# Sums for the last norm gathered group by group in the gelu stage, spectra fetched back by column group, rows joined in PSUM or on VectorE

## The chip, the cores and the metric

One core of a Trainium2 chip. The metric is the device time of one execution in microseconds. TensorE (PE), VectorE (DVE), ScalarE (ACT), GpSimd (POOL) and the queue of SyncE (SP) run side by side and wait for one another by semaphores; each takes its instructions in order.

## What is computed

Two layers on x of 4 x 32 images of 128 x 128 pixels, float32. Layer 0 is a group norm and a Fourier neural operator block with attention; its last part, which the change touches, is this, for each of the 128 images:

```python
def _fno_layer(x, conv_w, skip_w, oh, ow, inner_norm=False, act=False):
    skip = jnp.einsum('bixy,oi->boxy', x, skip_w)
...
    xf = _spectral_conv(x, conv_w, oh, ow)
    if inner_norm:
        xf = _inorm(xf)
    y = xf + skip
    if act:
        y = jax.nn.gelu(y, approximate=False)
...
a = _inorm(p + xa, attn_w, attn_b)
an = _inorm(a, norm2_w, norm2_b)
m = _fno_layer(an, m0cw, m0sw, H, W, inner_norm=True, act=True)
m = _fno_layer(m, m1cw, m1sw, H, W, inner_norm=True, act=False)
out = _inorm(m, mon_w, mon_b) + a
```

So two variances per image are wanted before the rows can be formed: that of the convolution's output, and that of its sum with the skip. In the frequency domain they are an energy (the sum of squared products of spectrum and weights) and a cross term (products with the spectrum itself). Layer 1 is a group norm and a spectral convolution with 32 x 32 x 128 x 65 complex weights.

## The kernel before

The kernel is a row of blocks (p1 to p8), each with its own semaphores and a barrier at its end. Blocks p5 (lines 1450 to 1643) and p6 (lines 1647 to 1788) are touched. NGRP = 16 groups of GI = 8 images go through p5, in NB = 4 batches of GPB = 4 groups; KW = 33 columns and KH = 64 rows of complex numbers are the low frequencies.

**p5, the gelu stage.** One step of each queue per group g, written out in the order of `body(b)`; `lagged(b, u, k, f)` runs f for the group k steps behind.
- SP (L1484): `load` brings the mixed images of a group into one of four buffers `mg`, once `scale` has used it; all loads of a batch stand together, then the planes of the second convolution's weights (L1498, 2 MB), and `hidden_back(b)` (L1493), which waits for the four stores of a batch and fetches the batch's spectra from DRAM, turned so that an image lies on a partition (`yt`).
- GpSimd (L1506): `stage` (L1510) copies the group's columns out of `tt`; `store` (L1512) two steps behind writes the group's spectrum `yo` to DRAM `ys`. At its end it waits for all stores.
- TensorE (L1528): `inverse_h` (L1434), `forward_h` of the group before (L1534), `inverse_w` (L1442) into `pi`, `forward_w` of the group before (L1541, L1542).
- ScalarE (L1560): `rows_back` (L1565, `pz` to `zs`), `forward_copy` of the group before (L1572, L1573), `gelu` (L1584) with a Square of its result (L1587), `sines_copy` of the group before (L1579).
- VectorE (L1600): `scale` (L1609, `mg` by `c1b`, both in SBUF), `sum_squares` of the group before (L1620), `add` (L1615, adds `pi` from PSUM), `copy_out` of the group before (L1628 to L1630, forms `yo`).

`add` sets free `pi` and starts `gelu`; `forward_h` needs gelu's result; `copy_out` needs `sines`. At the end one matmul (L1557) sums the squares over the partitions into `pq`, and a small operation (L1643) takes them.

**p6, the last norm.** `product` (L1155) multiplies a group of columns (COLS: 8, 8, 8 and 9 of the 33) of the spectra by the weight planes, in five VectorE operations. After each group ScalarE sums its squares (L1173), and VectorE its products with `yt` (L1757). Column 0 is made symmetric by two matmuls (L1683, L1685). Then the first root (L1763) gives the convolution's scale r, the second (L1769) that of the sum. `rows_ready` (L1776) joins r times the products and the attention's spectrum `pa`, which ScalarE has scaled (L1712); PE transposes each column (L1693), ScalarE copies chunks of four columns into `tt` (L1728), and a matmul with a diagonal matrix (L1697) spreads the factor of each image over the partitions as `c1b` (L1788), for p7. In p4 (L1257) rows are joined in the way that the change brings to p6: a matmul with a diagonal matrix in the place of the transpose's identity.

## Time and profile before

| | us |
|---|---|
| median of 3 runs | 1037.12 |
| lowest, highest | 1036.88, 1043.51 |
| profiled execution, its time | 1038.12 |
| its span | 1036.1 |
| its mean granted TensorE clock | 0.906 |
| PE, DVE, ACT, POOL busy | 794.1, 678.6, 404.9, 319.8 |

The span is from the first to the last instruction of one execution; the time holds about 2 us around it. Times in rows are counted from the span's start. In the rows, PEclk is the share of TensorE's full clock that was granted; of two instructions of one engine the second may begin before the first one's end, as they overlap in the engine. In brackets stands the idle time before an instruction and what ended it. A group's row gives count, busy us, mean ns of one, and the idle us before them.

### The profile page before, as it was taken

Reading aid. Unit: us, or ns where it says so; the run is one execution under the profiler, and the core shown is the slowest. Engines: PE = TensorE matmul, PEld = TensorE weight load, DVE = VectorE, ACT = ScalarE, POOL = GpSimd, SP = SyncE. Lnnn points to the kernel's source line nnn. Section 1 sums busy time; section 2 is a strip of 40 time slices with the busy share of each in tenths; the row PEclk is TensorE's granted clock in tenths of the full one; section 3 lists DMA queues with packets and bytes.
Section 4 is the critical chain, followed back from the end, with each engine's and each line's share of the span. In section 5 each row is a group of like instructions: output and inputs, shape, how many; then the busy total and the mean of one; then the engine's idle time right before and its main releaser. Section 6 shows DMA issues by size and latency. Waiting matters only on the chain. (4 is left out here: it accounts for less than half of the span.)

```text
span 1036.1 us, 37298 instructions
## 1 busy us (share of the span) xinstructions
PE 794.1 (77%) x16311; PEld 588.6 (57%) x16311; DVE 678.6 (65%) x1451; ACT 404.9 (39%) x919; POOL 319.8 (31%) x201
## 2 busy tenths in 40 slices
PE   0499496999999837999913999468777777876897
PEld 0366242222222316888703999457777777776786
DVE  4898499788888784566658999745555555553122
ACT  0199352222232353556533566333333333331121
POOL 0022376899999701111100000322222232210000
PEclk9999697999999958999955999888989899898899
DMA  9566643666555320544131576589999999998687
GB/s 367 111 189 175 139 88 108 245 219 187 180 181 187 91 59 23 171 119 118 40 75 40 165 198 174 115 188 243 289 286 287 285 285 281 286 283 179 191 242 221
DMA packets 284673, 189.45 MB, mean 183 GB/s; under 512 B 29396, under 2 KB 275893, under 8 KB 283381
## 3 DMA queue, kind: packets, MB, share of 16 engines
q1 hardware_dynamic: 207411, 139.95, 50.1%
q10 hardware_dynamic: 75138, 44.14, 16.9%
q0 software_dynamic: 2048, 4.36, 2.0%
q8 instruction: 46, 0.75, 0.3%
q14 instruction: 30, 0.25, 0.1%
HBM read 154.50 MB, written 33.07 MB: 181 GB/s over the span
## 5 line engine op out<-in xcount | busy, mean ns | idle before, releaser
L2089 PE MATMUL po<-pa,room 128*32 128x16 f32 x8320 | 146.6, 219 | 67.8 <-DMA room<-_L_conv_weight_imag_dram 49.4
L2089 PEld LDWEIGHTS po<-pa,room 128*32 128x32 f32 x8320 | 144.2, 162 | 75.4 <-issue 67.3
L1050 POOL TENSOR_TENSOR q<-lead 128x1536 f32<-128x1536 f32 (+1 forms) x49 | 163.5, 3368 | 17.5 <-PE acc L1087 15.1
L1133 DVE TENSOR_TENSOR q<-pw,lead 128x1536 f32<-128x1536 f32 (+1 forms) x84 | 139.0, 1703 | 15.2 <-PE acc L1087 11.9
L2042 POOL COPY cols<-y 128x512 f32<-128x512 f32 x32 | 36.8, 1151 | 325.9 <-PE px L2076 184.4
L1087 PE MATMUL acc<-q,pt 128*32 128x384 f32 (+1 forms) x1080 | 101.4, 487 | 11.8 <-DVE q L1133 11.8
L2230 DVE TENSOR_TENSOR osl<-po,neg 128x128 f32<-128x128 f32 x64 | 18.4, 288 | 132.2 <-ACT neg L2163 132.2
L2163 ACT ACTIVATE neg<-po 128x272 f32<-128x272 f32 x32 | 12.7, 398 | 179.1 <-issue 165.4
L2076 PE MATMUL px<-wbat,cols 128*32 128x130 f32 x2176 | 76.8, 293 | 3.4 <-DVE wbat L2201 3.0
L1087 PEld LDWEIGHTS acc<-q,pt 128*32 128x32 f32 x1080 | 27.7, 109 | 83.1 <-issue 54.6
L1434 PE MATMUL pz<-eh,ts 128*33 128x128 f32 x1024 | 66.2, 284 | 6.0 <-DMA ph<-const_ph_dram 3.7
L2076 PEld LDWEIGHTS px<-wbat,cols 128*32 128x32 f32 x2176 | 66.9, 119 | 4.3 <-DVE wbat L2201 3.1
L1442 PE MATMUL pi<-cw,zs 97*128 97x128 f32 x512 | 64.1, 278 | 2.7 <-ACT zs L1565 1.4
L1434 PEld LDWEIGHTS pz<-eh,ts 128*33 128x33 f32 x1024 | 58.3, 142 | 13.8 <-issue 8.0
L997 ACT ACTIVATE ms<-pm,vec 128x512 f32<-128x512 f32 x32 | 22.0, 689 | 106.5 <-PE pm L990 103.0
L1442 PEld LDWEIGHTS pi<-cw,zs 97*128 97x128 f32 x512 | 59.6, 192 | 5.4 <-ACT zs L1565 3.4
L2255 DVE TENSOR_TENSOR yall<-yall,po 128x1024 f32 (+1 forms) x16 | 19.5, 1222 | 56.4 <-PE po L2117 56.4
L2212 DVE COPY pa<-px 32x260 f32<-32x260 f32 x128 | 49.6, 424 | 5.0 <-PE px L2076 3.6
L2152 ACT ACTIVATE pa<-px 32x260 f32<-32x260 f32 x128 | 41.2, 369 | 8.8 <-PE px L2076 7.9
L960 DVE TENSOR_TENSOR room<-gt,pw 128x1408 f32<-128x1408 f32 (+1 forms) x26 | 42.0, 1671 | 2.8 <-PE psc L893 2.2
L392 POOL DMA_DIRECT2D xs<-xst x16 | 14.1, 880 | 93.9 <-ACT xst L426 93.9
L1515 POOL DMA_DIRECT2D ys<-yo x16 | 13.2, 826 | 94.9 <-DVE yo L1630 92.3
(341 smaller groups left out, 1544.8 us busy)
## 6 DMA issues: line engine op xcount, KB each, us to landing
room<-_L_conv_weight_real_dram ACTq DMA_DIRECT2D x32, 520.0 KB, 8.6
room<-_L_conv_weight_imag_dram ACTq DMA_DIRECT2D x32, 520.0 KB, 11.3
room<-_L_conv_weight_real_dram SPq DMA_DIRECT2D x32, 520.0 KB, 6.4
room<-_L_conv_weight_imag_dram SPq DMA_DIRECT2D x32, 520.0 KB, 9.7
lead<-xns SPq DMA_DIRECT2D x64, 192.0 KB, 3.0
lead<-wv SPq DMA_DIRECT2D x16, 576.0 KB, 6.0
yall<-in_x_dram SPq DMA_DIRECT2D x4, 2048.0 KB, 14.5
xd<-in_x_dram SPq DMA_DIRECT2D x16, 512.0 KB, 4.2
```

The costliest lines, as they stand in the source:

```text
L960: V.tensor_tensor(z[:, j % 2, :, 0:nd], bc(bc(w, 1, NB), 3, NT), bc(xx, 2, nd), ALU.mult).then_inc(s_z, 1)
L997: nc.scalar.activation(ms[:, u], pm[u][:, :], ACT.Identity, bias=v1("cbeta")).then_inc(s_mc, 1)
L1050: nc.gpsimd.tensor_tensor(q2[:, t % 2, :, :, 0:m], bc(weights(blk, n), 2, NB), spectra(blk), ALU.mult).then_inc(s_qp, 1)
L1087: e = nc.tensor.matmul(acc[u][rows, 0:3 * m].rearrange("p (r m) -> p r m", r=3), pt[:, k, rows], qk[:, :, b, 0:m], start=(k == order[0]), ...
L1133: V.tensor_tensor(q1[:, t % 2, :, :, 0:m], bc(pw[t % 4][:, 0:3 * m].rearrange("p (r m) -> p r m", r=3), 2, NB), spectra(blk), ALU.mult).th ...
L1434: m = nc.tensor.matmul(pz[64 * v:64 * v + KW, 128 * i:128 * i + 128], ts[:, u % 2, :, i], eh[:, 128 * v:128 * v + 128], start=True, stop=True)
L1442: m = nc.tensor.matmul(pi[:, 128 * i:128 * i + 128], zs[0:KP, u % 2, i, :], cw[:, :], start=True, stop=True)
L2042: nc.gpsimd.tensor_copy(cols[:, u, 0:2], near if c_ < NCHK - 1 else y1v[:, 0:64:63])
L2076: m = nc.tensor.matmul(px[u][g:g + 32, o:o + 2 * KWF], cols[:, u, q if p == 0 else 3 - q, s, 32 * b:32 * b + 32], wbat[:, b, at:at + 2 * K ...
L2089: e = nc.tensor.matmul(po[u][32 * g:32 * g + 32, 512 * q + 16 * m:512 * q + 16 * m + 16], wsl[u][:, :, q * KWF + KWF - 1 - kw], xsl[u][:, ...
L2152: act.activation(re[:, b].rearrange("i q c w -> i q (c w)"), src[:, b].rearrange("i q c w -> i q (c w)"), ACT.Copy)
L2212: V.tensor_copy(re[:, b].rearrange("i q c w -> i q (c w)"), src[:, b].rearrange("i q c w -> i q (c w)"))
```

## The change

- In p5 the spectrum's squares are taken by group: ScalarE squares `yo` two steps behind (`square`), GpSimd multiplies the squares by two tables three steps behind (`weigh`, in the place of its stores), VectorE sums each over its 64 rows four steps behind (`sum_energies`, between `sum_squares` and `add`, from the second batch on). The last group has a form of its own (`sum_last`). Two more matmuls of one column sum over the partitions, with the weight 1 or 2 of each column. VectorE forms the two tables once, from the weight planes, after the first `copy_out` (`energy_weights`); they lie in `fh` and `bmean`, which are not used any more.
- SP issues the stores, in step order with the loads; `yo` has two buffers instead of four. `hidden_back` fetches each batch's spectra in four column groups with a semaphore each.
- In p6 all sums of squares and cross products go. Both variances come from the sums of p5, the first root is asked for at the start, and the second one's result is taken after the first product. The products come in five parts (8, 8, 4, 8 and 5 columns). For the first three parts (20 columns) PE joins: two matmuls with diagonal matrices into the same PSUM region, one for `pa`, one for the products. For the last 13 columns VectorE joins, and PE transposes. The mean goes in by a matmul of its own. PSUM has six banks for the chunks instead of four.

```diff
-                def load(b):
-                    for u in range(GPB):
...
-                        sp.dma_start(mg[:, u], mixr[:, bass.ds(g * GI, GI), :]).then_inc(s_mg[u], 16)
+                def load(g):
+                    wait(sp, s_m5, g + 1 - GPB)
+                    sp.dma_start(mg[:, g % GPB], mixr[:, bass.ds(g * GI, GI), :]).then_inc(s_mg[g % GPB], 16)
+                def store(g):
+                    sp.wait_ge(s_e2, g + 1)
+                    sp.dma_start(ys[g * GI:g * GI + GI].rearrange("i m k -> m i k"), yo[:, g % 2]).then_inc(s_yo[g % 2], 16)
                 def hidden_back(b):
                     for q in s_yo:
-                        sp.wait_ge(q, 16 * (b + 1))
-                    sp.dma_start(yt[32 * b:32 * b + 32].rearrange("p w r h -> p (w r h)"), ys[32 * b:32 * b + 32].rearrange("i m k -> i (m k)")).then_inc(s_yt, 16)
...
+                        sp.wait_ge(q, 16 * (GPB // 2) * (b + 1))
+                    for (lo, hi), q in zip(COLS, s_yt):
+                        sp.dma_start(yt[32 * b:32 * b + 32, lo:hi].rearrange("p w r h -> p (w r h)"),
+                                     ys[32 * b:32 * b + 32, 2 * lo:2 * hi].rearrange("i m k -> i (m k)")).then_inc(q, 16)
+                for r in range(2):
+                    sp.dma_start(tab[:, r], bass.AP(mpl.tensor, 2 * M2 + r * M2, [[KH, KW], [0, 2], [1, KH]])).then_inc(s_tb, 16)
+                sp.dma_start(mw[:, :], c["mw"]).then_inc(s_tb, 16)
+                for t in range(NGRP + 2):
+                    if t + GPB < NGRP:
+                        load(t + GPB)
+                    if t == 1:
+                        sp.dma_start(room[:, 2 * M2:4 * M2], bass.AP(mpl.tensor, 2 * M2, [[0, 128], [1, 2 * M2]])).then_inc(s_m1, 16)
+                    if t >= 2:
+                        store(t - 2)
+                        if (t - 1) % GPB == 0:
+                            hidden_back((t - 1) // GPB - 1)
...
-                def store(b, u):
-                    g = GPB * b + u
-                    pool.wait_ge(s_e2, g + 1)
-                    pool.dma_start(ys[bass.ds(g * GI, GI)].rearrange("i m k -> m i k"), yo[:, u]).then_inc(s_yo[u], 16)
+                def weigh(b, u):
+                    g = GPB * b + u
+                    pool.wait_ge(s_yq, g + 1)
+                    if g == 0:
+                        pool.wait_ge(s_wt5, 1)
+                    wait(pool, s_ws, g - 1)
+                    v = yq[:, u % 2]
+                    nc.gpsimd.tensor_tensor(ye[:, u % 2], v, bc(wgt[:, 0], 1, GI), ALU.mult)
+                    nc.gpsimd.tensor_tensor(v, v, bc(wgt[:, 1], 1, GI), ALU.mult).then_inc(s_we, 1)
...
                         lagged(b, u, 0, stage)
-                        lagged(b, u, 2, store)
+                        lagged(b, u, 3, weigh)
                 each_batch(body)
...
+                weigh(NB - 1, GPB - 3)
+                weigh(NB - 1, GPB - 2)
+                pool.wait_ge(s_yq, NGRP)
+                nc.gpsimd.tensor_tensor(ye[:, (GPB - 1) % 2], yq[:, (GPB - 1) % 2], bc(wgt[:, 0], 1, GI), ALU.mult).then_inc(s_we, 1)
...
+                pe.wait_ge(s_ws, NGRP)
+                pe.wait_ge(s_tb, 48)
+                for i in range(2):
+                    nc.tensor.matmul(pq[:, i + 1:i + 2], part[:, i, :], mw[:, :], start=True, stop=True)
                 nc.tensor.matmul(pq[:, 0:1], ysq[:, :], ones[:, 0:1], start=True, stop=True).then_inc(s_q5, 1)
...
+                def square(b, u):
+                    g = GPB * b + u
+                    act.wait_ge(s_e2, g + 1)
+                    wait(act, s_ws, g - 1)
+                    act.activation(yq[:, u % 2], yo[:, u % 2], ACT.Square).then_inc(s_yq, 1)
...
                         lagged(b, u, 1, sines_copy)
+                        lagged(b, u, 2, square)
                 each_batch(body)
+                square(NB - 1, GPB - 2)
                 forward_copy(NB - 1, GPB - 1)
                 sines_copy(NB - 1, GPB - 1)
+                square(NB - 1, GPB - 1)
@@ -1622,24 +1665,73 @@
...
-                    wait(dve, s_yo[u], 16 * b)
+                    wait(dve, s_yo[u % 2], 16 * nth(b, u))
+                    wait(dve, s_yq, g - 1)
...
+                def energy_weights():
+                    dve.wait_ge(s_tb, 48)
+                    re, im = tab[:, 0], tab[:, 1]
+                    E, C = wgt[:, 0], wgt[:, 1]
+                    ch_ = tv.link
+                    ch_(V.tensor_tensor(E, re, re, ALU.mult))
+                    ch_(V.tensor_tensor(C, im, im, ALU.mult))
+                    ch_(V.tensor_tensor(E, E, C, ALU.add))
+                    ch_(V.tensor_copy(C, re))
...
+                    ch_(V.tensor_scalar(E[0:2, 32:33], E[0:2, 32:33], 0.5, None, ALU.mult))
+                    V.memset(wgt[0:2, :, 0:1], 0.0).then_inc(s_wt5, 1)
+                def sum_last():
+                    u, g = GPB - 1, NGRP - 1
+                    v = sines[:, :].rearrange("m u i k -> m (u i k)").rearrange("m (i h) -> m i h", i=GI)
+                    dve.wait_ge(s_e2, NGRP)
+                    dve.wait_ge(s_yq, NGRP)
+                    dve.wait_ge(s_wt5, 1)
+                    tv.link(V.tensor_tensor(v, yq[:, u % 2], bc(wgt[:, 1], 1, GI), ALU.mult))
...
+                    dve.wait_ge(s_we, NGRP)
+                    V.reduce_sum(part[:, 0, bass.ds(g * GI, GI)], ye[:, u % 2], axis=AX.X).then_inc(s_ws, 1)
+                def sum_energies(b, u):
+                    g = GPB * b + u
+                    dve.wait_ge(s_we, g + 1)
+                    V.reduce_sum(part[:, 0, bass.ds(g * GI, GI)], ye[:, u % 2], axis=AX.X)
+                    V.reduce_sum(part[:, 1, bass.ds(g * GI, GI)], yq[:, u % 2], axis=AX.X).then_inc(s_ws, 1)
                 def body(b):
                     for u in range(GPB):
                         lagged(b, u, 0, scale)
                         lagged(b, u, 1, sum_squares)
+                        if b:
+                            sum_energies(b - 1, u)
                         lagged(b, u, 0, add)
                         lagged(b, u, 1, copy_out)
+                        if b == 0 and u == 1:
+                            energy_weights()
                 each_batch(body)
                 sum_squares(NB - 1, GPB - 1)
+                sum_energies(NB - 1, 0)
+                sum_energies(NB - 1, 1)
                 copy_out(NB - 1, GPB - 1)
+                sum_energies(NB - 1, 2)
+                sum_last()
...
+                for i, n in enumerate(("e1", "cross")):
+                    ch.link(V.tensor_copy(v1(n), pq[:, i + 1:i + 2]))
                 ch.link(V.tensor_scalar(v1("ysq"), pq[:, 0:1], 1.0 / (HH * WW), None, ALU.mult))
...
+            TURN = (1, 2, 3, 0, 4, 5, 6, 7, 8)
+            PARTS = COLS[0:2] + ((16, 20), (20, 28), (28, KW))
+            PART_OF = (0, 0, 1, 1, 2, 3, 3, 4, 4)
+            JOINED = 3
@@ -1679,111 +1770,97 @@
...
-                    for j in chunks:
-                        lo, hi = kw_of(j)
-                        wait(pe, s_trc, n - 3)
-                        for kw in range(lo, hi):
-                            m = nc.tensor.transpose(ps[n % 4][:, 128 * (kw - lo):128 * (kw - lo) + 128], zp[:, kw].rearrange("p r h -> p (r h)"), ident[:, :])
-                        m.then_inc(s_tr, 1)
-                        n += 1
...
+                    pe.wait_ge(s_z, PART_OF[TURN[n]] + 1)
+                    wait(pe, s_trc, n - NBANK + 1)
+                    for kw, o in slots(n):
+                        if PART_OF[TURN[n]] >= JOINED:
+                            m = nc.tensor.transpose(o, zp[:, kw].rearrange("p r h -> p (r h)"), ident[:, :])
+                            continue
+                        nc.tensor.matmul(o, pa[:, kw].rearrange("p r h -> p (r h)"), dg[:, 0, :], start=True, stop=False)
+                        m = nc.tensor.matmul(o, zp[:, kw].rearrange("p r h -> p (r h)"), dg[:, 1, :], start=False, stop=(kw > 0))
+                        if kw == 0:
+                            pe.wait_ge(s_dc, 1)
+                            m = nc.tensor.matmul(o, dcm[:, :], ident[:, :], start=False, stop=True)
+                    m.then_inc(s_tr, 1)
+                pe.wait_ge(s_pg, 1)
...
-                A.activation(pa[:, :, :, :], pa[:, :, :, :], ACT.Copy, scale=v1("g")).then_inc(s_pg, 1)
-                product_energy(0, 1)
-                act.wait_ge(s_sa, 1)
-                A.activation(cs[:, :], psy[:, 0:128], ACT.Copy).then_inc(s_cs, 1)
-                act.wait_ge(s_sc, 1)
-                squares(2, psy[:, 128:256], 4)
-                squares(3, psy[:, 128:256].rearrange("p (r h) -> p r h", r=2)[:, :, 32], 5)
-                for g in range(1, len(COLS)):
-                    product_energy(g, g + 3)
...
+                A.activation(pa[:, PARTS[JOINED][0]:KW], pa[:, PARTS[JOINED][0]:KW], ACT.Copy, scale=v1("g")).then_inc(s_ps, 1)
...
+                V.tensor_scalar(dg[:, 0, :], ident[:, :], v1("g"), None, ALU.mult).then_inc(s_pg, 1)
+                root.ask(V, r, e1)
+                ch.link(V.tensor_scalar(cross, cross, w1, 2.0, ALU.mult, ALU.mult))
+                V.memset(dcm[:, :], 0.0)
                 dve.wait_ge(s_m1, 16)
...
+                def part_ready(g):
+                    lo, hi = PARTS[g]
+                    dve.wait_ge(s_yt[lo // 8], 16 * NB)
+                    if hi > COLS[lo // 8][1]:
+                        dve.wait_ge(s_yt[lo // 8 + 1], 16 * NB)
                     last = product(ch, V, zp, yt, t6[:, g % 2], lo, hi)
+                    if g >= JOINED:
+                        ch.link(last)
+                        dve.wait_ge(s_ps, 1)
+                        last = V.scalar_tensor_tensor(zp[:, lo:hi], zp[:, lo:hi], r, pa[:, lo:hi], ALU.mult, ALU.add)
                     last.then_inc(s_z, 1)
-                    if g == 0:
...
-                    ch.link(V.scalar_tensor_tensor(tx[:, g % 2, 0:hi - first], zp[:, first:hi], 2.0, yt[:, first:hi], ALU.mult, ALU.mult, accum_out=cr[:, g:g + 1]))
-                cross, e1 = v1("cross"), v1("e1")
-                ch.link(V.reduce_sum(cross, cr[:, 0:5], axis=AX.X))
...
-                ch.link(V.reduce_sum(e1, en[:, 0:6], axis=AX.X))
-                root.rsqrt(dve, ch, V, r, e1)
...
+                root.given_to(dve)
+                ch.link(V.reciprocal(r, r))
...
-                root.rsqrt(dve, ch, V, t, var)
...
+                root.ask(V, t, var)
+                part_ready(0)
+                root.given_to(dve)
+                ch.link(V.reciprocal(t, t))
                 mulv(ch, V, gm, t, scalar["mon_w"])
                 mulv(ch, V, r, r, gm)
-                dve.wait_ge(s_pg, 1)
...
-                    rows_ready(q).then_inc(s_zp, 1)
+                V.tensor_scalar(dg[:, 1, :], ident[:, :], r, None, ALU.mult).then_inc(s_dg, 1)
+                part_ready(1)
                 mulv(ch, V, c2, gm, w1)
+                V.tensor_scalar(dg[:, 2, :], ident[:, :], c2, None, ALU.mult).then_inc(s_dc2, 1)
+                mulv(ch, V, t, v1("g"), v1("mu"))
+                ch.link(V.tensor_tensor(mean, scalar["mon_b"], scalar["attn_b"], ALU.add))
+                ch.link(V.tensor_tensor(mean, mean, t, ALU.subtract))
...
+                V.tensor_tensor(dcm[:, 0:1], mean, t, ALU.subtract).then_inc(s_dc, 1)
+                for g in range(2, len(PARTS)):
+                    part_ready(g)
                 dve.wait_ge(s_bc, 1)
```

## Rows read from the trace of the kernel before

**Rows 1.** Windows, stage and tail: length, PE, PEld, DVE, ACT, POOL busy, PEclk, DMA share, GB/s.
```profile
410.98:512.62 101.64, 100.68 (x1018) 88.14 (x1019) 62.53 (x87) 59.02 (x89) 16.95 (x27) 1.00 0.43 114
512.62:526.00 13.38, 5.00 (x26) 3.35 (x24) 4.04 (x10) 3.43 (x6) 1.63 (x2) 0.67 0.21 47
```

**Rows 2.** Order of time of VectorE, one step of p5: start, us busy.
```profile
430.95 1.21 DVE L1615 TENSOR_TENSOR pre<-pre,pi 128x1024 f32<-128x1024 f32 x1
...
434.70 0.17 DVE L1628 COPY yo<-pw 66x8 f32<-66x8 f32 x1 [2.55 <-ACT sines L1579]
...
435.44 1.21 DVE L1609 TENSOR_TENSOR pre<-mg,c1b 128x1024 f32<-128x1024 f32 x1
...
437.70 1.21 DVE L1615 TENSOR_TENSOR pre<-pre,pi 128x1024 f32<-128x1024 f32 x1
```

**Rows 3.** The same of ScalarE.
```profile
434.51 1.01 ACT L1565 ACTIVATE zs<-pz 97x1024 f32<-97x1024 f32 x1
```

**Rows 4.** The same of TensorE.
```profile
435.57 2.05 PE L1442 MATMUL pi<-cw,zs 97*128 97x128 f32 x16
```

**Rows 5.** Groups of instructions by form, VectorE, whole span.
```profile
L1615 DVE TENSOR_TENSOR pre<-pre,pi 128x1024 f32<-128x1024 f32 x16 | 19.3, 1209 | 8.0 <-PE pi L1442 8.0
```

**Rows 6.** Order of time, 166 to 173 us, VectorE and GpSimd.
```profile
166.42 0.69 DVE L967 TENSOR_REDUCE mx<-sco 128x16 f32<-128x512 f32 x1
167.14 0.69 DVE L968 TENSOR_TENSOR sco<-sco,mx 128x512 f32<-128x512 f32 x1
...
168.36 7.28 POOL L809 TENSOR_TENSOR q<-lead 128x1536 f32<-128x1536 f32 x2 [2.49 <-DMA lead<-wv]
...
169.19 3.14 DVE L968 TENSOR_TENSOR sco<-sco,mx 128x512 f32<-128x512 f32 x1
```

**Rows 7.** Groups by form, GpSimd.
```profile
L796 POOL TENSOR_TENSOR room<-gt,xrm 128x640 f32<-128x640 f32 x24 | 30.6, 1273 | 10.4 <-PE psc L893 10.3
```

**Rows 8.** Groups by form, ScalarE.
```profile
L426 ACT ACTIVATE xst<-f 66x512 f32<-66x512 f32 x16 | 9.2, 577 | 3.5 <-DMA xs<-xst 3.5
```

**Rows 9.** Order of time, 663 to 665 us, the start of p8.
```profile
663.14 1.14 POOL L2042 COPY cols<-y 128x512 f32<-128x512 f32 x1 [141.45 <-POOLq L1797]
...
663.59 1.16 DVE L2184 TENSOR_TENSOR sq<-y 128x256 f32<-128x256 f32 x1
```

**Rows 10.** Order of time, the end of p5 and the start of p6.
```profile
517.01 0.39 ACT L1572 ACTIVATE even<-pf 128x264 f32<-128x264 f32 x1 [0.73 <-PE pf L1534]
...
519.52 0.45 PE L1557 MATMUL pq<-ones,ysq 128*128 128x1 f32 x2
...
520.87 0.81 POOL L1515 DMA_DIRECT2D ys<-yo  x1 [2.54 <-DMA ys<-yo]
524.20 0.30 SPq L1496 DMA_DIRECT2D yt<-ys  x1
...
526.01 1.28 ACT L1711 ACT_TABLE_LOAD   x1 [6.74 <-PEq L1450]
```

**Rows 11.** Order of time, p6.
```profile
533.61 0.35 DVE L1153 TENSOR_TENSOR vec<-vec,sc 128x1 f32<-128x1 f32 x2
...
536.06 0.69 DVE L1160 TENSOR_TENSOR t<-room,yt 128x512 f32<-128x512 f32 x1
...
539.86 1.23 DVE L1757 SCALAR_TENSOR_TENSOR t6x<-zp,yt 128x1024 f32<-128x1024 f32 x1
...
554.82 4.47 DVE L1778 SCALAR_TENSOR_TENSOR zp<-zp,vec,pa 128x1024 f32<-128x1024 f32 x4
...
563.77 0.42 ACT L1863 ACTIVATE ts<-room 128x264 f32<-128x264 f32 x1 [0.45 <-PEq L1647]
```

**Rows 12.** Windows over the joined rows of p4 (columns as in Rows 1).
```profile
388.00:394.00 6.00, 3.51 (x16) 3.52 (x17) 5.62 (x10) 0.80 (x2) 0.00 (x0) 0.50 0.00 0
394.00:400.50 6.50, 6.50 (x58) 6.34 (x56) 1.22 (x7) 4.13 (x8) 0.00 (x0) 0.99 0.01 3
```

**Rows 13.** A window of the last stage (columns as in Rows 1).
```profile
720.00:737.00 17.00, 12.76 (x648) 12.27 (x648) 8.99 (x37) 5.85 (x19) 4.52 (x5) 0.90 1.20 291
```

140 lines of the change are left out of this document (58 added, 82 removed).

## The prediction

> **What bounds the kernel now.** I read the page first (busy shares, the 40 slices), then the chain that ended last, then windows over the stretch that the change touches, then the order of time on each engine there, then groups by form. The page shows no single bound: the kernel is a row of stages with a barrier after each, and the chain that ended last holds only the last stage's work. So a change in the gelu stage (blocks p5 and p6, lines 1450 to 1788) is read from these two stages alone, and a microsecond gained or lost there moves all that follows by the same microsecond. In the middle of p5 PE looks full, 100.68 of 101.64 us busy; its tail, from the last `add` to the next block, is 13.38 us [rows 1].
>
> p5 goes in 16 steps of 8 images. A busy PE is not yet the bound; the step's length is where nothing waits. One step on VectorE: `add` (L1615) at 430.95, `copy_out` from 434.70, `scale` (L1609) at 435.44, `sum_squares` after it, the next `add` at 437.70, so 6.75 us [rows 2]. The only idle stretch of that queue is the 2.55 us ahead of `copy_out`, put down to ScalarE's `sines`. ScalarE runs gelu, Square, `sines` and, from 434.51, `rows_back` [rows 3], behind that same `add`. That is a closed loop: `add` to `copy_out` 3.75 (gelu, Square and `sines` between), to `scale` 0.74, to `add` 2.26 (two instructions, issued 1.13 apart): 6.75, with no gap. A second loop ties with it: `add` to `rows_back` 3.56, to PE's `inverse_w` at 435.57 [rows 4] 1.06, which ends 2.05 later and lets the next `add` go 0.04 after: 6.71. PE's own sum is just under both. In 14 of 16 steps `add` waited for nothing: the two waits of 8.0 us are the first two steps [rows 5]. So whatever is put on VectorE between `scale` and `add` lengthens each step; the 2.55 us of idle lies elsewhere in the order and cannot hide it.
>
> **The change, part by part.** Times below count from the `add` of a step.
>
> (a) `sum_energies`, two reductions of 66x512, go between `sum_squares` and `add`, for steps 4 to 15. A reduction of 512 elements takes 0.69 [rows 6]; instructions here start 0.08 before the one ahead ends, so 0.61 each, 1.22 a step, 14.6 in 12 steps. In the first loop, nothing covers them. Bounds: nothing, if some queue hides them against my reading, and 1.4 with both in full.
>
> (b) `weigh` on GpSimd: two multiplications of 66x512. The nearest row is 1.27 for 640 elements [rows 7], pro rata 1.02. They follow ScalarE's new `square`, which starts after `sines`, where `rows_back` stood, at 3.56, and takes 0.57 (the row of this shape [rows 8]), so GpSimd starts near 4.3. `scale` is issued at 4.49, and both its inputs lie in SBUF. What such a meeting costs, the trace shows twice. The subtraction of line 968 takes 0.69 alone and 3.14 when GpSimd's 128x1536 multiplication had begun 0.83 before it; it ends just behind the first of the two [rows 6]. L2184, two SBUF inputs too, starts 0.69 before a GpSimd copy ends, takes 1.16 and ends 0.47 behind it [rows 9]. So `scale` waits for GpSimd's first multiplication, to 5.3: 0.8 late; the second one then waits for `scale`. It happens from step 3 on, 13 times: 10.4. Bounds: nothing (`scale` gets in first: the margin is 0.2 us) and 1.9 (both multiplications ahead of it).
> The Trainium skill (GPSIMD Engine Reference, Key points) says that the two engines share SBUF interfaces and collide when the VectorE instruction has two SBUF inputs or a 2-port mode. Of the VectorE work of a step that is `scale` alone; `add` and `copy_out` read one operand from PSUM, and the reductions have one input. By a wider rule (any VectorE instruction on SBUF) the second multiplication would hold `sum_squares` too, some 13 more.
>
> (c) `energy_weights`, once, ahead of step 2's `scale`: 12 linked small operations. Linked ones go 0.195 apart (two in 0.35 busy [rows 11]), with 64 elements a little more: 2.4. Bounds 2.3 and 3.
>
> (d) ScalarE's `square` pushes `rows_back` by 0.53: the second loop becomes 7.24. That is below the first loop's new 8.77 (6.75 + 1.22 + 0.8), which hides it, in step 3 as well (7.55). Without (b) it would cost 0.5 once. The reads and writes behind it (`s_yq`, `s_ws`, `s_we`, two buffers each) are a step old where they are asked. GpSimd's `stage` copy now queues behind `weigh`, done near 8.0; PE wants it at 9.5.
>
> (e) The stores move from GpSimd's queue to SP's, behind `load`, which waits for `scale` of the same step. `copy_out` needs the buffer two steps later: free. The plane load (2 MB) goes out earlier, on nobody's path. The three table loads cost SP about 1.3 before `load(4)`, which is wanted four steps later: free.
>
> So the last `add` comes 2.4 + 0.8 + 12 x 2.02 = 27.4 later.
>
> (f) The tail, from the last `add`. Before: `forward_copy` at 4.39, `copy_out` to 8.0, the store issued at 8.25, its landing waited for, SP's fetch at 11.58, next block at 13.38 [rows 10]. Now ScalarE's `square(14)` stands ahead of the last `forward_copy` and waits for `sum_energies(12)`, at 7.0 (`sum_squares` from 4.5, two reductions from 5.65), so `forward_copy` starts at 7.55, and all behind it, `copy_out(15)` included, is 3.15 later: it ends at 11.1. Then `square(15)` to 11.8, GpSimd to 12.9, which holds VectorE's product of two SBUF inputs to 13.6, two reductions to 14.9, three small matmuls (0.5 for one, [rows 10]) to 16.3, three linked copies to 16.9, barrier 0.4 (0.45 of idle on ScalarE behind its last copy in p6 [rows 11]): 17.3. SP runs beside it: store 11.2, landed about 14.5 (3.3 as before), four fetches to 16.3. So +3.9; bounds +2.5 and +6 (a barrier like the old one, 1.5, behind SP).
>
> (g) p6. Before: 526.01 to 563.77, 37.8 us. A wait for the fetch, four products of columns with their sums, small operations with two roots, and from 554.82 the rows. Now on VectorE, from the block's start: factors 0.8, five small ones and the first root 2.9 (the table load of 1.28 and two roots end at 1.8), first product 3.9 to 6.8, second root's factors to 7.65, product of 8 columns 3.7 (3.80 from issue to issue [rows 11], one link less) to 11.3, means 1.4, 4 columns 2.1 (half of 3.8, and a little for five starts) to 14.8, 8 joined columns 3.8 + 1.1 (four joins of 29 columns take 4.47 [rows 11]) to 19.7, 5 joined columns 2.5 + 0.9 to 23.1, then PE and ScalarE for five columns 1.9: 25.0, barrier 25.4. Saved 12.3. What hides the matmuls is VectorE's pace: 20 columns of two matmuls each. At 1.2 GHz PE gave 3.51 busy for 8 columns of one matmul, at 2.4 GHz 6.50 for 28 [rows 12], so 0.43 and 0.23 each; PE starts at 7.7 in the lower level, is raised as it was in p4 after the first two chunks, and is through 20 columns by 19. If the clock stayed low: 40 x 0.43 = 17.2 to 25, then 13 transposes: the saving is 9.5. The upper bound, VectorE alone, is 13. The first column group should have landed by the start (issued 14.5 into the tail).
>
> Sum: 27.4 + 3.9 - 12.3 = +19.0. The profiled execution took 1038.12 us (span 1036.1), 1.0 over the median of the runs, 1037.12; I put the difference on the median: 1056.
>
> **The rivals.**
> R1, `scale` gets in ahead of GpSimd: (b) falls, (d) costs 0.5, the tail loses 0.7: 2.4 + 0.5 + 14.6 + 3.3 - 12.3 = +8.5, 1045.6. For it: a margin of 0.2 us on semaphores; against: that margin already holds 0.15 for GpSimd's start.
> R2, `scale` waits for both multiplications: 12 x 3.1 + 1.9 + 2.4 + 4 - 12.3 = +33, 1070. Against: in [rows 6] a second multiplication stood right behind the first (two in 7.28), and VectorE came in between, 0.3 us after half of their time.
> R3, not slower: the loop is PE's after all. If VectorE's chain had slack that the records hide, the reductions and the collision would go into the 2.55 us and the step would stay 6.75 as long as the additions stay under about 2. Then only (c), (f) and (g) count: 2.4 + 3.9 - 12.3 = -6, 1031. For it: PE 99% busy. Against: [rows 5], `add` never waits for PE after the second step. It decides from the point at which `add` shows idle time before it.
> R4, PE's clock. PE would be busy 6.7 of 8.8 us. In the last stage's windows it is 12.76 of 17 and granted 0.90 [rows 13], so near 2.4 GHz with longer gaps. If it fell to 1.2 GHz each step would be PE's, twice 6.7: +4.6 more a step, 12 x 4.6: 1111. The Trainium skill (TensorE: Matmul & The Clock Gate, A second HAM failure mode) tells of a kernel whose short idles between groups made the clock swing; by [rows 13] I give it little.
> R5, the gain of p6 doesn't come (fetches by column group land late, the clock stays low): 3 to 4 more, inside the range.
>
> **How the numbers follow.** Forecast (with R5) 0.64, R1 0.17, R2 0.08, R3 0.08, R4 0.03. About 1% is what a measurement of this kernel can tell from no change: 10.4 us. R1 and R3 lie inside it (0.25, less a little of each that falls outside): same 0.22; faster by more needs R3 with the best p6 and tail: 0.05; slower 0.73. The range leaves out R3, R4 and part of R2, and takes in R1's lower side and (b) and (g) at their bounds: 1043 to 1066.
>
> **What would show it.** `add` to `add` of 8.0 (R1), 8.8 (mine), 9.8 (R2) or 6.75 (R3); `scale` at 2.0 instead of 1.2; two reductions of 0.69 ahead of `add` and no idle time there; the tail near 17, p6 near 25.5, its matmuls under VectorE's products. I am wrong if `add` shows idle time put down to PE, or if p5 ends less than 15 us later than before.

## The result and the profile after

| | before | changed |
|---|---|---|
| median, measured side by side | 1040.13 us (4 runs) | 1052.88 us (4 runs) |
| lowest, highest | 1036.88, 1043.51 | 1052.48, 1054.52 |
| profiled execution, its time and span | 1038.12, 1036.1 | 1052.57, 1050.6 |

The ratio is 1.0128 [1.0099, 1.0157]: slower by 1.3%, 12.8 us. The forecast was +19.0, put on 1037.12, the median of the first three runs of the kernel before; beside the changed kernel that median was 1040.13.

The windows over the same three stretches, in the changed kernel (columns as in [rows 1]): from the first to the last `add`, the tail, the attention stage p6.

```profile
410.91:531.25 120.34, 104.92 (x1020) 90.62 (x1020) 78.91 (x123) 64.42 (x102) 54.57 (x39) 0.97 0.34 96
531.25:548.94 17.69, 7.00 (x27) 5.43 (x26) 10.63 (x21) 5.08 (x9) 6.36 (x6) 0.57 0.19 47
548.94:574.12 25.18, 14.34 (x97) 13.45 (x97) 21.80 (x55) 8.18 (x15) 0.00 (x0) 0.70 0.16 44
```

Against 101.64 and 13.38 [rows 1] and a p6 from 526.01 to 563.77 [rows 10, 11] that is +18.70, +4.31 and -12.58. `add(0)` stands within 0.07 of where it was, so the next stage begins 10.35 later (574.12 against 563.77). The span grew by 14.5: the other 4.1 us came in the two stages behind, whose code is the same.

One step of p5, VectorE and GpSimd in order of time, with ScalarE's `square` (L1627), which feeds GpSimd. `add` is L1658, `scale` L1652, the two sums L1711 and L1712.

```profile
455.13 0.62 ACT L1627 ACTIVATE yq<-yo 66x512 f32<-66x512 f32 x1
455.36 0.17 DVE L1673 COPY yo<-pw 66x8 f32<-66x8 f32 x1 [2.58 <-ACT sines L1613]
...
455.83 2.61 POOL L1544 TENSOR_TENSOR ye<-yq,bmean 66x512 f32<-66x512 f32 x1 [3.79 <-ACT yq L1627]
456.10 1.21 DVE L1652 TENSOR_TENSOR pre<-mg,c1b 128x1024 f32<-128x1024 f32 x1
...
457.23 1.21 DVE L1663 TENSOR_REDUCE ysq<-sq 128x8 f32<-128x1024 f32 x1
...
458.36 0.67 DVE L1711 TENSOR_REDUCE part<-ye 66x8 f32<-66x512 f32 x1
458.40 1.26 POOL L1545 TENSOR_TENSOR yq<-yq,bmean 66x512 f32<-66x512 f32 x1
...
458.95 0.68 DVE L1712 TENSOR_REDUCE part<-yq 66x8 f32<-66x512 f32 x1
...
459.54 1.21 DVE L1658 TENSOR_TENSOR pre<-pre,pi 128x1024 f32<-128x1024 f32 x1
```

Compare [rows 2]. The idle time ahead of `copy_out` is still 2.58: the two sums do not use it, they stand behind `sum_squares` and make the step 7.97 instead of 6.75 to 6.79. And the meeting that I priced went the other way: GpSimd's first multiplication begins 0.27 ahead of `scale`, and it is GpSimd that waits (2.61 us, where the same shape right behind it takes 1.26), while `scale` keeps its 1.21. Groups over ten such steps show that this is no accident of one step:

```profile
L1544 POOL TENSOR_TENSOR ye<-yq,bmean 66x512 f32<-66x512 f32 x11 | 28.7, 2610 | 41.6 <-ACT yq L1627 41.6
L1545 POOL TENSOR_TENSOR yq<-yq,bmean 66x512 f32<-66x512 f32 x11 | 13.9, 1263 | 0.0
L1652 DVE TENSOR_TENSOR pre<-mg,c1b 128x1024 f32<-128x1024 f32 x10 | 12.1, 1210 | 0.0
```

Steps 1 to 3 are different: 6.45, 9.31, 8.95, then twelve of 7.96 to 7.99. Step 2 has the 2.5 us of `energy_weights`. In step 3 nothing new stands on VectorE, yet `add` waits 2.12 for TensorE (compare [rows 4], where `inverse_w` takes 2.05). TensorE and VectorE in order of time, then windows over the same stretch:

```profile
429.02 2.00 PE L1564 MATMUL pf<-ph,yall 128*128 128x65 f32 x16 [2.19 <-ACT yall L1618]
...
431.81 3.78 PE L1451 MATMUL pi<-cw,zs 97*128 97x128 f32 x16 [0.78 <-ACT zs L1599]
...
435.62 1.22 DVE L1658 TENSOR_TENSOR pre<-pre,pi 128x1024 f32<-128x1024 f32 x1 [2.12 <-PE pi L1451]
```
```profile
429.00:433.00 4.00, 3.19 (x21) 3.06 (x22) 2.57 (x5) 3.30 (x6) 2.08 (x1) 0.81 0.21 50
433.00:437.00 4.00, 4.00 (x17) 3.09 (x15) 1.73 (x2) 0.12 (x1) 2.08 (x3) 0.50 0.65 165
```

TensorE had stood idle for 2.19 and 0.78 us behind the table work; then its clock was granted at 0.50, the lower level of 1.2 GHz, and `inverse_w` took 3.78. Not all of the step's 2.2 us is the clock: e3 parts it.

The tail, in order of time. `forward_copy` is L1606, the last `copy_out` L1673 to L1675, `sum_last` L1703 to L1706; compare [rows 10].

```profile
538.26 0.63 ACT L1627 ACTIVATE yq<-yo 66x512 f32<-66x512 f32 x1 [2.83 <-DVE part L1712]
...
538.79 0.37 ACT L1606 ACTIVATE even<-pf 128x264 f32<-128x264 f32 x1
...
541.93 0.41 DVE L1675 TENSOR_TENSOR yo<-pw,sines 66x256 f32<-66x256 f32 x1
...
543.08 1.26 POOL L1555 TENSOR_TENSOR ye<-yq,bmean 66x512 f32<-66x512 f32 x1 [1.63 <-ACT yq L1627]
543.44 1.44 DVE L1703 TENSOR_TENSOR sines<-yq,bmean 66x512 f32<-66x512 f32 x1
...
546.45 0.99 PE L1590 MATMUL pq<-mw,part 66*128 66x1 f32 x4 [4.97 <-DVE part L1706]
```

`forward_copy` starts 7.54 behind the last `add` (7.55 had been worked out), `copy_out(15)` ends 11.1 behind it. And here the meeting goes as priced: GpSimd began 0.36 ahead and keeps its 1.26, VectorE's product takes 1.44.

p6 ends on VectorE, product after product, with the last join (compare [rows 11], where four joins stood together at the end):

```profile
567.02 1.29 DVE L1833 SCALAR_TENSOR_TENSOR zp<-zp,vec,pa 128x1024 f32<-128x1024 f32 x1
...
570.81 0.89 DVE L1833 SCALAR_TENSOR_TENSOR zp<-zp,vec,pa 128x640 f32<-128x640 f32 x1
571.61 0.28 DVE L1865 COPY c1b<-pbc 128x128 f32<-128x128 f32 x1
```

### The profile page after: what moved, and what is told of

Same layout as the page of the kernel before. It is cut to its first block and busy times, and to the rows that moved or that the text cites. A ratio compares the mean times of both kernels' runs of the same rounds, so it can differ in the third digit from the quotient of the medians.

```text
span 1050.6 us, 37548 instructions
## 1 busy us (share of the span) xinstructions
PE 809.2 (77%) x16374; PEld 600.5 (57%) x16374; DVE 691.3 (66%) x1490; ACT 403.8 (38%) x922; POOL 361.7 (34%) x216
## 5 line engine op out<-in xcount | busy, mean ns | idle before, releaser
L2240 ACT ACTIVATE neg<-po 128x272 f32<-128x272 f32 x32 | 12.7, 397 | 182.2 <-issue 167.9
L1544 POOL TENSOR_TENSOR ye<-yq,bmean 66x512 f32<-66x512 f32 x15 | 36.4, 2429 | 68.9 <-ACT yq L1627 68.9
```

The source lines that it names most:

```text
L1544: nc.gpsimd.tensor_tensor(ye[:, u % 2], v, bc(wgt[:, 0], 1, GI), ALU.mult)
```

## The experiments

Times of blocks in microseconds, each from one profile: first to last `add`; last `add` to p6; p6; the two stages behind it (p7, p8), which no edit but e10's touches. The ratio is to the kernel before, beside which each was timed. The stages ahead of p5 are untouched too, and yet the first instruction of p5 stood anywhere from 400.4 us (e2) to 406.6 us (e3) behind the start. So of a kernel with a single run the blocks tell what an edit did, and its total does not.

| kernel | steps 2, 3, later | adds | tail | p6 | p7 | p8 | median (runs) | ratio |
|---|---|---|---|---|---|---|---|---|
| before | 6.76, 6.76, 6.78 | 101.64 | 13.4 | 37.8 | 99.3 | 373.0 | | |
| e0, before again | 6.76, 6.76, 6.78 | 101.64 | 13.4 | 37.7 | 99.6 | 374.3 | 1040.79 (1) | |
| changed | 9.31, 8.95, 7.97 | 120.34 | 17.7 | 25.2 | 99.2 | 377.3 | 1052.88 (4) | 1.0128 |
| e7, changed again | 9.31, 8.95, 7.97 | 120.99 | 17.7 | 24.7 | 103.0 | 375.5 | 1057.81 (1) | |
| e1 | 9.30, 8.77, 7.24 | 111.4 | 17.7 | 24.7 | 101.6 | 376.9 | 1046.44 (7) | 1.0057 [1.0030, 1.0084] |
| e2 | 9.30, 8.04, 6.79 | 105.35 | 15.3 | 25.0 | 100.2 | 375.7 | 1039.89 (10) | 0.9988 [0.9963, 1.0013] |
| e3 | 6.76, 7.22, 7.97 | 117.3 | 17.7 | 24.7 | 99.6 | 376.6 | 1051.48 (4) | 1.0102 [1.0065, 1.0140] |
| e5 | 6.77, 6.75, 6.79 | 101.44 | 14.0 | 24.7 | 102.9 | 375.5 | 1032.91 (6) | 0.9936 [0.9916, 0.9956] |
| e11, e5 again | 6.77, 6.76, 6.79 | 102.39 | 14.5 | 24.7 | 99.5 | 376.5 | 1032.95 (7) | 0.9927 [0.9901, 0.9953] |
| e10 | 6.77, 6.76, 6.79 | 102.31 | 14.6 | 28.8 | 97.9 | 376.1 | 1033.27 (8) | 0.9923 [0.9898, 0.9948] |
| e4 | 9.31, 8.91, 8.57 | 127.91 | 18.2 | 24.7 | 101.6 | 374.4 | 1059.60 (1) | |
| e6 | 9.31, 8.95, 8.95 | 132.19 | 18.2 | 24.7 | 103.2 | 376.8 | 1069.62 (1) | |
| e8 | 9.31, 8.74, 7.97 | 120.6 | 16.2 | 24.7 | 102.9 | 375.0 | 1053.45 (1) | |
| e9 | 9.31, 8.96, 7.97 | 121.21 | 17.7 | 27.3 | 99.3 | 377.1 | 1059.73 (1) | |

**e1: the sums behind `add`, into the idle time ahead of `copy_out`.**

```diff
-                        if b:
-                            sum_energies(b - 1, u)
                         lagged(b, u, 0, add)
+                        if b:
+                            sum_energies(b - 1, u)
```

> The changed kernel with one edit: sum_energies stands behind add instead of ahead of it, same groups, all else unchanged. Theory A (the two reductions stand in VectorE's closed loop): the step of p5 falls from 7.97 to 7.24, where the second loop (add, rows_back behind square, inverse_w) takes over; 12 steps of 0.73 make 8.8 us, so about 1044. Theory B (the step is set by GpSimd's stage copy or by PE): the step stays at 7.97 and the time at 1052.9.

The step fell to 7.24, which is the second loop of step (d), ScalarE's `square` ahead of `rows_back`. It now shows itself as the idle time ahead of `add`:

```profile
463.20 1.21 DVE L1663 TENSOR_REDUCE ysq<-sq 128x8 f32<-128x1024 f32 x1
464.77 1.22 DVE L1658 TENSOR_TENSOR pre<-pre,pi 128x1024 f32<-128x1024 f32 x1 [0.37 <-PE pi L1451]
```

So the sums had cost what stood between 7.24 and 7.97, because a second loop was waiting under the first one.

**e2: `square` ahead of gelu as well, and the sums one step sooner.**

```diff
+                        lagged(b, u, 2, square)
                         lagged(b, u, 0, gelu)
                         lagged(b, u, 1, sines_copy)
-                        lagged(b, u, 2, square)
...
-                        if b:
-                            sum_energies(b - 1, u)
                         lagged(b, u, 0, add)
+                        lagged(b, u, 3, sum_energies)
                         lagged(b, u, 1, copy_out)
...
-                sum_energies(NB - 1, 0)
```

> The changed kernel with three edits in the order only: sum_energies behind add and three steps behind instead of four, square ahead of gelu instead of behind sines, and the last steps to match. Theory A: both additions now lie in stretches where their engine waited, so the step returns to 6.75; 12 steps of 1.22 and the 0.5 of step 3 make 15, and the tail loses about 2 because forward_copy of the last group no longer waits for a sum: about 1036. Theory B (GpSimd's weigh, now later, delays the stage copy and with it PE): a step of 7.2 or more, 1041 and above.

The step is 6.79, as before the change, with all the new work in it. TensorE is busy all the time now (window over five steps):

```profile
464.00:498.00 34.00, 33.88 (x343) 29.56 (x343) 27.04 (x41) 22.43 (x36) 14.31 (x15) 1.00 0.37 99
```

That is as low as TensorE's own sum lets the step go, and the tail is 2.4 shorter, as `square(14)` no longer waits for the sums. The median is that of the kernel before.

**e3: `energy_weights` ahead of `add(0)`.**

```diff
+                        if b == 0 and u == 0:
+                            energy_weights()
                         lagged(b, u, 0, add)
                         lagged(b, u, 1, copy_out)
-                        if b == 0 and u == 1:
-                            energy_weights()
```

> The changed kernel with one edit: energy_weights stands ahead of the first add, where VectorE waited 6.4 us for PE, instead of behind the first copy_out. Theory A: step 2 gets back the 2.5 us of the twelve operations, and step 3, in which TensorE was granted 1.2 GHz after two idle stretches of 2.2 and 0.8 us, gets back 1.7 to 2.2 more: p5 shorter by 4.2 to 4.7, about 1048.5. Theory B (the fall of the clock in step 3 comes from elsewhere): only 2.5, and a step of 8.9 with PEclk 0.5 is still there.

```profile
435.32 2.05 PE L1451 MATMUL pi<-cw,zs 97*128 97x128 f32 x16 [0.51 <-ACT zs L1599]
...
437.41 1.22 DVE L1658 TENSOR_TENSOR pre<-pre,pi 128x1024 f32<-128x1024 f32 x1 [0.39 <-PE pi L1451]
```

Step 2 lost its 2.5, step 3 1.73 of its 2.2. That is what `inverse_w` lost (2.05 instead of 3.78, with the clock at 1.00 now), so the fall of TensorE's clock in step 3 came from the idle time that the table work had made. The 0.46 that step 3 keeps (7.22) is the second loop of step (d): `square` ahead of `rows_back`, and `add` waiting 0.39 for TensorE. In this execution the clock was low at `add(0)` instead (step 1 took 7.30 and one in the middle 8.33), so only 3.0 us came through in the profile, and only 1.4 in the medians (1051.48), under the 4.2 to 4.7 of theory A and the 2.5 of theory B.

**e4: who holds the shared access; `square` ahead of `sines`.** GpSimd's first multiplication begins 1.05 ahead of `scale` instead of 0.27.

```diff
                         lagged(b, u, 0, gelu)
+                        lagged(b, u, 2, square)
                         lagged(b, u, 1, sines_copy)
-                        lagged(b, u, 2, square)
```

> The changed kernel with one edit: ScalarE's square stands ahead of sines instead of behind it, so that GpSimd's first multiplication starts about 1 us ahead of scale instead of 0.27. In the changed kernel scale took its 1.21 and the multiplication 2.61 instead of 1.26, so VectorE had the shared access although its record begins later. Theory A (who comes first keeps it for a whole instruction, and VectorE comes some tenths before its record begins): scale is recorded longer than 1.21, by 0.2 to 0.6, GpSimd's first multiplication takes 1.26 and the second is stretched; the step is 8.7 or more. Theory B (VectorE always goes first): scale stays at 1.21, the first multiplication is stretched to about 2.4, and the step is 8.5 (7.97 and the 0.53 by which sines comes later).

```profile
465.47 1.27 POOL L1544 TENSOR_TENSOR ye<-yq,bmean 66x512 f32<-66x512 f32 x1 [4.75 <-ACT yq L1627]
...
466.52 1.30 DVE L1652 TENSOR_TENSOR pre<-mg,c1b 128x1024 f32<-128x1024 f32 x1
...
466.70 2.26 POOL L1545 TENSOR_TENSOR yq<-yq,bmean 66x512 f32<-66x512 f32 x1
```

Now the first multiplication keeps its time; `scale` is held for 0.09 only, as the other ends 0.22 behind its start, and the second one waits for `scale`. The step grew to 8.57 (`sines`, and so `copy_out`, 0.6 later), 1059.6 us in one run. Too small an overlap to settle it, so e6 made it larger.

**e6: the same, with a small product of the tables on GpSimd first**, whose result nobody reads.

```diff
+                    nc.gpsimd.tensor_tensor(dummy[:, u % 2], bc(wgt[:, 1, 0:56], 1, 2), bc(wgt[:, 0, 0:56], 1, 2), ALU.mult)
                     nc.gpsimd.tensor_tensor(ye[:, u % 2], v, bc(wgt[:, 0], 1, GI), ALU.mult)
```

> Edit on e4_square_ahead_of_sines: a small extra product of the tables (66x112, thrown away) on GpSimd ahead of its first multiplication, so that this starts some 0.7 us ahead of scale instead of 1.05 and is still at work for 0.5 to 0.6 us when scale is due (0.2 in e4). Theory A (the engine whose instruction came first keeps the shared access to its end, and the other waits): scale is held 0.3 to 0.5 us more than in e4 (1.5 to 1.8 us in its record, or as much later), the first multiplication keeps its 1.27, the step grows from 8.57 to about 8.9 to 9.1. Theory B (VectorE takes the access at once, GpSimd is held): scale 1.21 to 1.30, the first multiplication 2.3 to 2.6, the step stays 8.57.

```profile
468.71 1.27 POOL L1546 TENSOR_TENSOR ye<-yq,bmean 66x512 f32<-66x512 f32 x1
...
469.38 1.68 DVE L1654 TENSOR_TENSOR pre<-mg,c1b 128x1024 f32<-128x1024 f32 x1
...
469.94 2.25 POOL L1547 TENSOR_TENSOR yq<-yq,bmean 66x512 f32<-66x512 f32 x1
```

Theory A. `scale` is held for 0.47 in each of the last 13 steps (1.67 to 1.71), the multiplication is not, and the step is 8.95, 0.38 more (1069.62 us, one run). A price of the kind that I had put on (b) exists: it is paid at a lead of 0.67, and at 0.27 it isn't. Why VectorE goes first at 0.27 is not shown; the start of a record need not be the moment at which the engine asks for the access.

**e8: the tail alone, `forward_copy(15)` ahead of `square(14)`.**

```diff
+                forward_copy(NB - 1, GPB - 1)
                 square(NB - 1, GPB - 2)
-                forward_copy(NB - 1, GPB - 1)
                 sines_copy(NB - 1, GPB - 1)
```

> Edit on the changed kernel, its tail alone: ScalarE does forward_copy(15) ahead of square(14), which waited 2.83 us for the energies of group 12. Theory A (that wait is what makes the tail 17.65 us long): forward_copy(15) starts about 3.4 us earlier, copy_out(15) some 2 to 3 us earlier, and the last add to the next stage takes 14.8 to 15.8 us. Theory B (VectorE's queue of the last sums is as long by itself): 17.2 to 17.7. The steps stay at 7.96.

The tail took 16.2 instead of 17.7; 14.8 to 15.8 was expected. `forward_copy` started 5.5 behind the last `add` and not 4.1, as TensorE's clock fell there and `forward_h` took 3.12 (2.00 at the full clock), and the end then hung on GpSimd: the sums of group 14 waited 1.16 for its second multiplication. Half of the gain was given back to the next in line.

**e9: two more parts of the spectrum joined by VectorE.** `JOINED = 3` becomes 1.

> Edit on the changed kernel: two more of the five parts of the attention's spectrum (columns 8 to 16 and 16 to 20) are joined by VectorE and not in PSUM. Theory A (VectorE sets the end of this stage, and the gain of the change there is the energies and squares taken out of it, with the joins in PSUM adding their own length): the stage takes 1.9 to 2.1 us more, one join of 1024 elements a partition at 1.2 to 1.3 and one of 512 at 0.68, so 27.1 to 27.3 instead of 25.2. Theory B (TensorE, with two products for each column at its low clock at first, or ScalarE's copies set the end): 25.2 or less.

p6 took 27.3: theory A. VectorE sets its end, and each 512 elements a partition that TensorE joins in PSUM save 0.7 to 0.9 (2.1 to 2.6 for three times 512). The first part would add one join more, 1.3, so that with none in PSUM the stage would take about 28.6 (an estimate), still far under 37.8. Where the rest of the 12.6 us comes from, VectorE's order of time shows. In the kernel before p6 began at 526.00 with VectorE idle until the fetch had landed; in the changed one it begins at 548.94, the fetch (issued at 544.61) lands beside the last sums of the tail, and small operations fill the time up to the first product:

```profile
529.24 0.69 DVE L1160 TENSOR_TENSOR t<-room,yt 128x512 f32<-128x512 f32 x1 [8.59 <-DMA yt<-ys]
```
```profile
551.68 0.68 DVE L1169 TENSOR_TENSOR t<-room,yt 128x512 f32<-128x512 f32 x1
```

So 3.2 us is the wait for the fetch, 5.4 the cross products that stood between the products of columns (L1756 and L1757, the largest part), and 3.2 the joins (5.2 on VectorE before, 2.0 now). ScalarE's squares ran beside VectorE, which waited 0.27 for each of the two roots. Whether it matters that the fetch comes in four groups was not tried: it was issued 5.0 us ahead of its first use, and in the kernel before the whole of it took 4.9 us to land.

**e5: e2, with `energy_weights` between `add(1)` and `copy_out(0)`, and the tail of e8.** The sum of squares goes to TensorE ahead of the wait for the energies.

```diff
-                square(NB - 1, GPB - 2)
                 forward_copy(NB - 1, GPB - 1)
+                square(NB - 1, GPB - 2)
...
                         lagged(b, u, 0, add)
-                        lagged(b, u, 3, sum_energies)
-                        lagged(b, u, 1, copy_out)
                         if b == 0 and u == 1:
                             energy_weights()
+                        lagged(b, u, 3, sum_energies)
+                        lagged(b, u, 1, copy_out)
```

> Edit on e2_sums_and_square_in_gaps: energy_weights goes between add(1) and copy_out(0), where VectorE was idle for 2.55 us; in the tail ScalarE does forward_copy(15) ahead of square(14), and TensorE sums the squares ahead of the two sums of energies. Theory A (the steps are bounded by TensorE, 33.88 us busy of 34 in e2, and the long steps 2 and 3 come from VectorE's 2.5 us of table work and the clock that TensorE lost by it): steps 6.45, then 6.76 to 6.8 throughout, first to last add 101.5 (e2: 105.35), last add to the next stage 14.5 (e2: 15.3), the median some 4 to 5 us under e2's and 8 to 12 under the kernel before: 1029 to 1033. Theory B (what e2 still loses to the kernel before lies elsewhere, in the last stage, which took 375.7 to 377.3 in the changed kernels and 373.0 in the one before): the same gain in the stage, and the median no more than 5 to 8 us under the kernel before.

Theory A for the stage: no long step is left, and the stretch of the adds is back at 101.44. The time lies between: 1032.91 is inside theory A's 1029 to 1033, but the blocks of the adds, the tail and p6 are 12.7 us under those of before (140.1 against 152.8), and the median is only 7.7 under it, which is theory B's. It is the fastest of all, and e11 repeats it.

**e0 and e7: both kernels once more.**

> The kernel before once more, unchanged, for a second profile. In all changed kernels the two stages behind the one of the change, in which no instruction was touched, took 475.9 to 479.9 us together, and 472.3 in the one profile of the kernel before; the measured medians too lie some 2 to 5 us above what the profiles of the changed stages add up to. Theory A (spread from execution to execution): this profile shows 474 us or more in those two stages. Theory B (something that the change leaves behind makes them longer): 472 to 473 again.

> The changed kernel once more, unchanged, for a second profile of the same two stages (476.5 us in the first). Theory A (spread): anything from 472 to 480. Theory B: 476 to 477 again. Its steps: 6.45, 9.31, 8.95 (or less by up to 1.7 where TensorE's clock does not fall), then 7.96.

The two untouched stages took 472.3 and 473.9 in the kernel before, 476.5 and 478.5 in the changed one, and 475.9 to 479.9 in all the others but e10. The two groups do not overlap, though 473.9 is neither theory's number; with two profiles on one side, something more than spread is likely and not shown. Windows of 4 us show one place, TensorE's clock at the start of p7. First the kernel before, where the clock came up late in p6 and dipped briefly, then e5; of each the last window of p6 stands first.

```profile
559.80:563.80 4.00, 2.95 (x20) 2.76 (x18) 1.38 (x4) 2.97 (x7) 0.00 (x0) 0.80 0.00 0
563.80:567.80 4.00, 2.75 (x26) 2.78 (x28) 3.48 (x12) 0.40 (x1) 0.00 (x0) 0.63 0.67 193
567.80:571.80 4.00, 2.89 (x28) 2.47 (x25) 1.84 (x8) 1.33 (x2) 0.00 (x0) 0.94 0.41 107
```
```profile
546.60:550.60 4.00, 0.77 (x5) 0.53 (x5) 2.13 (x5) 1.24 (x4) 0.00 (x0) 0.98 0.00 0
550.60:554.60 4.00, 2.75 (x26) 2.79 (x28) 3.49 (x12) 0.39 (x1) 0.00 (x0) 0.50 0.67 193
554.60:558.60 4.00, 2.89 (x18) 2.44 (x15) 1.84 (x7) 1.33 (x2) 0.00 (x0) 0.50 0.43 112
558.60:562.60 4.00, 4.00 (x31) 3.49 (x31) 2.11 (x5) 0.00 (x0) 0.00 (x0) 0.50 0.83 225
```

With the joins in PSUM TensorE is busy, and at the full level, in the middle of p6; it then idles while VectorE makes the last product (0.77 busy of 4), and the clock falls just as the next stage begins. p7's length goes with how long it stays low. Where the first three windows of p7 were granted 0.50 (e5, e6, e7, e8) it took 102.9 to 103.2, where the clock came back in the third (e1, e4) 101.6, and where it came back in the second 99.2 to 100.2, the kernel before with its 99.3 and 99.6 among them.

**e10: e5 with TensorE kept busy there** by 24 products that nobody reads; **e11: e5 again**, beside it.

```diff
+                    if n == len(TURN) - 1:
+                        for i in range(9):
+                            nc.tensor.matmul(idle[:, 0:128], ident[:, :], ident[:, :], start=True, stop=True)
                     rows(n)
+                    if n == len(TURN) - 1:
+                        for i in range(6):
+                            nc.tensor.matmul(idle[:, 0:128], ident[:, :], ident[:, :], start=True, stop=True)
...
+                for i in range(5):
+                    nc.tensor.matmul(pf[:, 0:128], qh[:, :], qh[:, :], start=True, stop=True)
...
+                        if b == 0 and u == 0:
+                            for i in range(4):
+                                nc.tensor.matmul(pf[:, 0:128], qh[:, :], qh[:, :], start=True, stop=True)
```

> Edit on e5_gaps_tables_tail: 24 products that nobody reads (128x128 by 128) on TensorE where it stood idle: 9 ahead of the last columns of the attention stage (idle 2.30 us), 6 behind them, 5 at the start of the next stage and 4 between its first two groups of products. Theory A (what the changed kernels lose in the two untouched stages is the clock: their TensorE works at full clock in the attention stage, which ends the low spell early, then stands idle, and the clock falls again for 12 us at the start of the next stage, 0.50 0.50 0.50 0.81 by 4 us in e5, against 0.63 0.94 in the kernel before): the clock is 1.00 again within 4 us of that stage's start, the stage takes 98 to 99.5 us instead of 102.9, and the median lies 3 to 4 us under e5's. Theory B (the fall at that place follows no matter what TensorE does there): 102 to 103, and no gain; the extra products cost up to 0.5 us.

> e5_gaps_tables_tail once more, unchanged, on the chip of e10 and in its rounds, so that the two can be compared and e5's untouched stages have a second profile. By theory A: 102.9 us in the stage behind the attention, with 0.50 0.50 0.50 0.81 at its start, and 1031 to 1035 in the median. By theory B (spread): 99 to 103 whatever the clock at its start.

```profile
560.10:564.10 4.00, 3.91 (x48) 3.66 (x49) 3.41 (x12) 1.03 (x2) 0.00 (x0) 1.00 0.65 184
564.10:568.10 4.00, 3.96 (x48) 3.65 (x49) 3.29 (x10) 0.72 (x2) 0.00 (x0) 1.00 0.43 111
```

The clock stayed at 1.00 and p7 took 97.9, the shortest of all. But I had put the nine products in the wrong place: the idle 2.3 us lie ahead of the last but one group of columns, and they stood behind that wait, ahead of the last group. They held it up, many of them at the low level (0.60 granted from 554.6 to 558.6), and p6 took 28.8 instead of 24.7:

```profile
554.11 0.89 PE L1782 MATMUL ptr<-ident,zp 128*128 128x128 f32 x4 [2.14 <-DVE zp L1839]
554.79 3.62 PE L1795 MATMUL idle<-ident 128*128 128x128 f32 x18
...
558.25 0.27 PE L1782 MATMUL ptr<-ident,zp 128*128 128x128 f32 x1
```

So what TensorE does there sets the clock (theory A, in one profile; the eleven others of changed kernels began p7 at 0.50 to 0.58), and the net is nothing: 1033.27 (8 runs) against 1032.95. p8 stayed at 376.1. e11's profile had the clock at 0.50 and 0.82 and a p7 of 99.5, not the 102.9 of e5: the same kernel falls on either side from execution to execution, which theory A did not expect.

## Why the prediction was right, and where it was wrong

The side (slower by over 1%) was right and the time lay in the range, but the forecast change was 6 us too high, and one of its steps failed outright. That the time came within 3.1 us of 1056 is in part luck: the 10.4 us of the failed step did not come, and against that stood a base 3.0 higher than the one that I had added to, 1.7 from the clock and the time that the two stages behind added.

(a) The sums: 1.22 a step in the closed loop. Twelve steps grew by 13.96 together, 1.16 each, as steps late in the stretch were 6.78 already; 14.6 had been put down. Right, and R3 falls with it: 99% of busy time on TensorE hid nothing. e1 adds what the forecast could only suppose: the second loop at 7.24 is really there.

(b) `scale` delayed by 0.8 in 13 steps, 10.4 us: this is the step that failed. The timing was right (GpSimd near 4.3, `scale` 0.2 behind; measured 0.27 between them), the choice of rows was not: line 968's wait in [rows 6] had a lead of 0.83, that of L2184 in [rows 9] one of 0.45, and I carried their outcome to a lead of 0.2. What happened is R1's mechanism and its step of 8.0, to which I had given 0.17, against 0.64 for mine. The multiplication itself takes 1.26, not the 1.02 that I took pro rata from [rows 7]; GpSimd had the room for it.
The Trainium skill (SBUF — State Buffer, SBUF: two separate sides) says that, with two SBUF inputs on VectorE's side, whichever of the two engines starts first gets the shared pair for the whole instruction and the other fully blocks. At leads of 0.36 and more the traces agree: the loser does next to nothing until the other has ended. At 0.27 by the records' starts it would have made `scale` wait for the full 0.99 that was left of the multiplication; measured, `scale` waited for nothing, and the measurement decides.

(c) 2.5 (9.31 against 6.76, with 2.4 worked out). What I missed is behind it: while VectorE does the tables TensorE idles, its clock falls, and step 3 loses 1.7 by it (`inverse_w` 3.78 instead of 2.05). R4 had looked for that in the steady steps, where the clock stayed at 1.00, and not at the one-off gap. e3 and e5, which move the tables, take both away. My sign of being wrong, `add` with idle time put down to TensorE, came in step 3 alone (2.12 us), not as the bound of the steps that R3 meant.

(d) Hidden, as said, under the first loop from step 4 on, where the sums stand in that loop. In step 3, where I had hidden it as well behind the delay of (b), it showed as the 0.46 that e3 leaves: R1 had put 0.5 there. (e) Free, as said: no wait on a store shows in a step.

(f) 17.7 against 17.3 worked out, by the same chain: `square(14)` waiting for the sums, `forward_copy` at 7.54. e8 moves it and wins 1.5.

(g) 25.2 against 25.4; VectorE's pace sets it (e9). R5 did not come.

With (b) at nothing the sum was 8.6. Measured +10.4 up to the next stage: 1.7 from the clock in step 3, 0.5 from (d) there, and +0.4, +0.1, -0.3 and -0.6 by tail, tables, p6 and sums. R1, whose mechanism it was, had +8.5: it lacked the 1.7, had the tail 1.0 too short, and knew nothing of the stages behind. The rest of the medians' 12.8 must lie outside the stages of the change; in the profiles the two stages behind added 4.1. The clock at the start of p7 can make up to 3.7 of such a difference (e7). In the first profile of the changed kernel p7 was as short as before and all 4.1 lay in p8 (377.3 against 373.0). p8 took 374.4 to 377.3 in the twelve profiles of changed kernels and 373.0 and 374.3 in the two of the kernel before; why, stays open.

## What to carry to other kernels

A new pair of small instructions costs its full length or nothing depending on which side of one instruction it stands: find the closed loop, then look where its engine idles, and put the work there (1052.9 became 1032.9 with the same work in other places). A small instruction can hide under a longer loop and still cost in the one step in which that loop is not there yet. Take each loop down by turns, as the next one lies just under it. Two engines that meet within a few tenths of a microsecond are a question of who comes first: give both outcomes their own forecast, and take the lead of the row that one argues from as seriously as its length. A one-off gap on TensorE is paid twice if its clock falls in it, and a stage that uses it in the middle and lets it idle at the end leaves the bill to the stage behind.
